# An attention and channel-mix kernel: transposes of exp(q) issued from SyncE, bo added earlier, the moments of u of block 1 taken later

## The chip, the cores and the metric

The kernel runs on the 8 cores of one Trainium2 chip. Every core computes one batch element with its own copy of the weights, and nothing is exchanged between cores. The time is the device time of the slowest core, in microseconds (us). Five engines run side by side in each core, each through its own list of instructions: PE (TensorE, matrix products), DVE (VectorE), ACT (ScalarE), POOL (GpSimd) and SP (SyncE, which here issues DMAs and nothing else). They wait for one another by semaphores.

## What is computed

x is 8 x 4096 x 1024, float32; N is 4096, D is 1024. The reference, cut to what matters:

```python
# layer 0, first half: attention with both softmaxes taken apart, so that it is linear in v
q = softmax(x @ Wq, axis=-1)            # over the features of a row
k = softmax(x @ Wk, axis=-2)            # over the 4096 rows, for each feature
ctx = (k.T @ (x @ Wv)) * 0.125
y = (q @ ctx) / 1024
h = layernorm(x + y @ Wo + bo)
# second half: channel mix
h_prev = h shifted down by one row
xr = mu_r * h + (1 - mu_r) * h_prev
xk = mu_k * h + (1 - mu_k) * h_prev
out = layernorm(h + sigmoid(xr @ W_r) * (square(relu(xk @ W_k)) @ W_v))
```

## The kernel before

The rows of x are handled in 8 blocks ("windows", NW = 8) of 512 rows (T); a block has four tiles of 128 rows (NT = 4, index t). Products are in bf16 with 128x512 of output per PSUM bank; there are eight banks, two to a pair.

**First phase, to about 292 us.** For each block, x Wk, a running softmax over the rows, and G = k.T x, which is collected in `g_acc`. The product of Wv and Wo (`p_product`, giving `p_sb`) is slipped in.

**Turn, about 292 to 352 us.** `g_acc` is scaled to `gs` (`g_scale`). PE computes x Wq for block 0, tile by tile (`q_tile(0, t)`, line 456). DVE takes the maximum of a row (`q_max`, line 813), ACT exp (`q_exp`, line 648), and then, in the same list of ACT, issues the DMA that transposes the 128x1024 bf16 tile `qn` into `qT` (line 651, semaphores `qtr[t]`). PE transposes `gs` (`g_transpose`, line 406; ACT and DVE copy it out in turns, `gt_evict`), and forms M = G Wv Wo in eight steps (`m_product(c)`, line 423, 16 matmuls each: half h = 0 is copied out by ACT, h = 1 by DVE, `m_evict`, lines 636 and 805). Step c waits for the copies of step c - 2, since there are two pairs of banks; step 1 also waits for the exp of all four tiles (`e.wait_ge(qex, 2 if c == 0 else 4)`), whose pair it writes. The change speaks of this product as the Wv Wo product.

In that time SP issues the loads of x for blocks 0, 1 and 2 into the three float32 buffers `xw` (`load_x`, line 209, four DMAs of 512 KB each). Blocks 0 and 1 go as soon as `gs` is scaled (`gsa`, `gsv` of 4), block 2 once `gs` has been transposed (`gtm` of 8). DVE adds the bias bo to the loaded x (`add_bo(w, t)`, line 819, which waits until all four tiles of its block have landed), for block 0 behind the last four `m_evict`.

**Second turn, about 352 to 412 us.** u = exp(q) M for block 0 (`u_tile(0, j)`, line 477; two halves for each tile, j = 0 to 7, banks 2 and 3). DVE scales u by 1/sum of exp and adds x (`u_tile` on DVE, line 833), takes the statistics for the layer norm (`bn_stats`, line 840), `moments1` (lines 848 and 852), POOL takes the power -0.5 (`rstd1`, line 301), and DVE applies it (`h_apply`, line 859). Meanwhile PE runs q of block 1 (`q_window(1)`). h is then transposed on PE in eight parts (`h_transpose(0, c)`, line 493, banks 0 and 1), ACT evicts each with the row shift (`h_evict`, lines 670 to 677), and DVE mixes it into `xr` and `xk` (`mix`, lines 870 and 872). Between these come the eight u tiles of block 1. `q_tile(w, 3)` uses the pair of `q_tile(w, 0)`, the one that u uses as well, so `u_tile(1, 0)` waits for the last exp of block 1.

**Blocks, from about 412 us.** For each block w: `kf_window(w)` (xk W_k, line 511; ACT takes relu, DVE the square, `kf_square`, line 879), u of block w + 1, then `c_tile(w, j)` with both products of the mix (lines 530 and 541), with the transposes of h of block w + 1 between them, and q of block w + 2 at the end. Outputs are normed on ACT (`out_apply`) and stored by SP (`store`, line 216), which then waits for the store and loads x for block w + 3. For block 0 there is no u between `kf_window` and `c_tile`, since u of block 1 has been done in the second turn.

The order on each engine is written out by hand: each of the five programs is a plain list of calls, so an instruction that waits holds up everything behind it in its list. Loads of xT for q (`load_xq`, line 295) are issued from POOL.

The lines that matter most, from ACT's program and from SP's:

```python
            e.activation(qn[t][:], pair(q_pair(t)), ACT.Exp, bias=nmx[w % 2][:, t:t + 1],
                         scale=1.0, accum_out=qs[w % 2][:, t:t + 1]).then_inc(qex, 1)
            e.wait_ge(qex, n + 1)
            e.dma_start_transpose(
...
        e.wait_ge(gsa, 4)
        e.wait_ge(gsv, 4)
        load_x(0)
        load_x(1)
        e.wait_ge(gtm, NCH)
        load_x(2)
```

Of the kernel before, what the change touches and what calls it, by code (L numbers as in the profile page):

```python
# [12 lines left out]
D = 1024  # L13
# [3 lines left out]
NW = N // T  # L17
# [9 lines left out]
def build_nc():  # L27
# [178 lines left out]
    def sync_program(e):  # L206
# [6 lines left out]
        def store(w):  # L213
            for t in range(NT):
# [10 lines left out]
                    ).then_inc(lsm, 16)  # L225

# [5 lines left out]
        load_x(2)  # L232
        for w in range(NW):
            store(w)
            if w + 3 < NW:
                e.wait_ge(sto[w % 3], 64 * (w // 3 + 1))
                load_x(w + 3)
# [88 lines left out]
    def tensor_program(e):  # L326
# [246 lines left out]
        q_window(1)  # L573
        h_transpose(0, 0)
        h_transpose(0, 1)
        for j in range(8):
            u_tile(1, j)
            if j < 6:
                h_transpose(0, 2 + j)
# [16 lines left out]
    def scalar_program(e):  # L596
# [42 lines left out]
        def q_exp(w, t):  # L639
# [4 lines left out]
            if t == 0 and w >= 1:  # L644
                e.wait_ge(umm, 8 * w)
            if w:
# [3 lines left out]
            e.wait_ge(qex, n + 1)  # L650
            e.dma_start_transpose(  # L651
                out=qT[:].rearrange("p (c n) -> p c n", c=8)[:, :, 128 * t:128 * (t + 1)],
                in_=qn[t][:]).then_inc(qtr[t], 16)
# [76 lines left out]
        q_window(1)  # L730
        h_evict(0, 0)
        h_evict(0, 1)
        for c in range(2, 8):
            h_evict(0, c)
# [18 lines left out]
    def vector_program(e):  # L753
# [72 lines left out]
        def u_tile(w, j):  # L826
# [8 lines left out]
            if h == 1:  # L835
                for g in range(2):
                    if j == 1 and g == 0 and w >= 1:
                        e.wait_ge(va1, NT * w)
                    e.wait_ge(uev, 8 * w + 2 * t + g + 1)
                    e.bn_stats(bs1[:, 6 * (2 * t + g):6 * (2 * t + g + 1)],  # L840
                               xw[w % 3][:, t * D + 512 * g:t * D + 512 * (g + 1)]).then_inc(vb1, 1)
# [33 lines left out]
        def kf_square(w, ms):  # L875
            for m in ms:
                e.wait_ge(kfr, 8 * w + m + 1)
                k = ka[:, m * T:(m + 1) * T]
                e.tensor_tensor(k, k, k, ALU.mult).then_inc(kas, 1)
                if 1 <= w < NW - 2 and 2 <= m < 6:  # L880
                    add_bo(w + 1, m - 2)
# [61 lines left out]
        for c in range(8):  # L943
            if c in (2, 4, 6):
                gt_evict(c + 1)
            m_evict(c)
            if c >= 4:
                add_bo(0, c - 4)
# [10 lines left out]
        add_bo(1, 0)  # L959
        for t in range(1, NT):  # L960
            q_max(1, t)
            add_bo(1, t)
        q_sums(1)
        e.wait_ge(lsm, 48)
        for j in range(8):
            mix(0, j)
            u_tile(1, j)
        moments1(1)
        for w in range(NW):
# [20 lines left out]
            kf_square(w, range(8))  # L990
            if 1 <= w < NW - 1:
# [70 lines left out]
```

## Time and profile before

| | us |
|---|---|
| median of 3 runs | 951.43 (950.12 to 951.53) |
| the profiled execution | 952.35 |
| its span on the slowest core (core 6), first to last instruction | 950.8 |
| spans of the eight cores | 940.6 to 950.8 |
| PE busy | 886.7 (93%) |
| DVE busy | 596.3 (63%) |
| ACT busy | 377.6 (40%) |
| POOL busy | 59.0 (6%) |

The profile is that of core 6. Busy times leave out DMA issues and waits. "PE 93%" is a share over all phases; the 40 slices of the page show 9 for nearly all slices, with a dip where M is formed and a smaller one in the second turn. In a timeline row stand the start, the duration, the engine, the line, the operation, out<-in with the shapes, and in brackets the idle time of the engine before it with what ended it. "ACTq", "SPq" and "POOLq" are DMA issues by those engines; their duration is the time in which the issuing engine was held, not that of the transfer. Rows of equal instructions in a line are merged (x8).

### The profile page before, as it was taken

How to read it: one execution, taken by the hardware profiler on the slowest of the kernel's cores; microseconds unless marked ns; L12 is line 12 of the kernel's file. 1: busy time of each engine (PE TensorE's matmuls, PEld its weight loads, DVE VectorE, ACT ScalarE, POOL GpSimd, SP SyncE). 2: the span in 40 equal slices, each digit the busy share in tenths (PEclk: the TensorE clock that was granted, in tenths of full speed). 3: DMA queues.
4: the chain of work that ended last, by engine and by line, in shares of the span. 5: the costliest groups of instructions: out<-in, count | busy, mean ns of one | idle time of the engine just before them, and what ended most of it. 6: DMA issues, size and time to landing. Idle time of an engine off the chain costs nothing.

```text
span 950.8 us, 13612 instructions; the slowest of 8 cores (940.6 to 950.8 us)
## 1 busy us (share of the span) xinstructions
PE 886.7 (93%) x4329; PEld 425.3 (45%) x4416; DVE 596.3 (63%) x1004; ACT 377.6 (40%) x825; POOL 59.0 (6%) x94
## 2 busy tenths in 40 slices
PE   5599999999999599699999999999999999989995
PEld 1244444444444244345445444444444444434442
DVE  0366660566665147657778767768777768776754
ACT  0334443444444121535335435444444443417442
POOL 5010010010000000000100000000000000010000
PEclk9899999999999799899999999999999999999998
DMA  9979999399332820400270280280180181012022
GB/s 123 144 104 163 126 141 154 54 142 150 61 39 68 198 88 17 73 1 1 46 220 1 35 232 1 31 235 2 23 223 21 18 192 58 12 34 90 1 89 89
DMA packets 73669, 83.20 MB, mean 88 GB/s; under 512 B 37632, under 2 KB 54016, under 8 KB 73600
## 3 DMA queue, kind: packets, MB, share of 16 engines
q0 software_dynamic: 28368, 39.85, 29.4%
q1 hardware_dynamic: 11440, 34.09, 10.0%
q10 hardware_dynamic: 33792, 8.39, 5.5%
q8 instruction: 37, 0.61, 0.3%
q14 instruction: 32, 0.26, 0.1%
HBM read 97.00 MB, written 16.78 MB: 120 GB/s over the span
## 4 chain that ended last, share of the span: by engine, by line
PE 82%; DVE 5%; issue 4%; ACTq 3%; DMA 2%; ACT 2%; POOL 1%; DVEq 0%; POOLq 0%
PE pd L511 11%; PE pd L374 11%; PE pd L477 11%; PE pd L346 10%; PE pd L541 10%; PE pd L530 10%; PE pd L456 9%; PE pd L493 3%; PE pd L389 3%; PE pd L423 3%; ACTq L651 2%; DMA wk_sb<-wk 2%; DVE xw L859 2%; PE pd L357 1%; ACT qn L648 1%
## 5 line engine op out<-in xcount | busy, mean ns | idle before, releaser
L374 PE MATMUL pd<-xn,kn 128*128 128x512 bf16 x498 | 120.7, 383 | 4.9 <-ACT kn L612 4.2
L477 PE MATMUL pd<-m_sb,qT 128*128 128x512 bf16 x503 | 115.7, 387 | 6.6 <-DVE xw L833 2.7
L541 PE MATMUL pd<-wv_sb,ka 128*128 128x512 bf16 x498 | 119.4, 379 | 0.7
L530 PE MATMUL pd<-wr_sb,xr 128*128 128x512 bf16 x502 | 119.1, 379 | 0.5
L511 PE MATMUL pd<-xk,wk_sb 128*128 128x512 bf16 x504 | 111.5, 379 | 2.1 <-DVE xk L872 1.7
L456 PE MATMUL pd<-wq_sb,xq 128*128 128x512 bf16 x498 | 110.4, 379 | 1.7 <-DVE xw L833 1.0
L346 PE MATMUL pd<-xt,wk_sb 128*128 128x512 bf16 x437 | 105.1, 379 | 0.6
L778 DVE SCALAR_TENSOR_TENSOR g_acc<-g_acc,al,pd 128x512 f32<-128x512 f32 x112 | 83.5, 747 | 14.8 <-PE pd L374 1.7
L701 ACT ACTIVATE th<-pd 128x512 f32<-128x512 f32 x64 | 38.4, 600 | 131.6 <-PE pd L530 131.6
L761 DVE TENSOR_REDUCE nmt<-pd 128x1 f32<-128x512 f32 x56 | 38.7, 691 | 80.4 <-PE pd L346 80.4
L612 ACT ACTIVATE kn<-pd 128x512 bf16<-128x512 bf16 x64 | 38.1, 598 | 111.6 <-PE pd L357 111.6
L477 PEld LDWEIGHTS pd<-m_sb,qT 128*128 128x128 bf16 x512 | 50.9, 100 | 67.8 <-issue 11.3
L511 PEld LDWEIGHTS pd<-xk,wk_sb 128*128 128x128 bf16 x512 | 50.0, 98 | 62.3 <-issue 2.2
L648 ACT ACTIVATE qn<-pd,nmx 128x1024 bf16<-128x1024 f32 x32 | 35.6, 1113 | 105.7 <-DVE nmx L813 91.9
L541 PEld LDWEIGHTS pd<-wv_sb,ka 128*128 128x128 bf16 x512 | 50.1, 98 | 60.5 <-issue 0.4
L456 PEld LDWEIGHTS pd<-wq_sb,xq 128*128 128x128 bf16 x512 | 49.9, 98 | 59.8 <-issue 1.5
L530 PEld LDWEIGHTS pd<-wr_sb,xr 128*128 128x128 bf16 x512 | 50.1, 98 | 50.8
L374 PEld LDWEIGHTS pd<-xn,kn 128*128 128x128 bf16 x512 | 47.8, 99 | 51.3 <-issue 6.0
L833 DVE SCALAR_TENSOR_TENSOR xw<-pd,rq,xw 128x512 f32<-128x512 f32 x64 | 47.6, 745 | 33.7 <-PE pd L477 33.4
L346 PEld LDWEIGHTS pd<-xt,wk_sb 128*128 128x128 bf16 x448 | 43.8, 98 | 52.6
L890 DVE SCALAR_TENSOR_TENSOR th<-th,pd 128x512 f32<-128x512 f32 x64 | 43.7, 684 | 32.6 <-PE pd L541 32.5
L870 DVE SCALAR_TENSOR_TENSOR xr<-pd,mur_sb,hr 128x512 bf16<-128x512 f32 x64 | 47.9, 748 | 23.4 <-ACT hk L677 23.4
(79 smaller groups left out, 967.5 us busy)
## 6 DMA issues: line engine op xcount, KB each, us to landing
xw<-x SPq DMA_DIRECT2D x32, 512.0 KB, 5.7
out<-xw SPq DMA_DIRECT2D x32, 512.0 KB, 3.4
xn<-x POOLq DMA_DIRECT2D x8, 1024.0 KB, 12.1
xq<-xT POOLq DMA_DIRECT2D x8, 1024.0 KB, 10.1
xt<-xT POOLq DMA_DIRECT2D x7, 1024.0 KB, 23.1
wk_sb<-wk POOLq DMA_DIRECT2D x8, 256.0 KB, 14.5
wavT_sb<-wavT POOLq DMA_DIRECT2D x1, 2048.0 KB, 24.8
wo_sb<-wo POOLq DMA_DIRECT2D x1, 2048.0 KB, 36.5
```

The costliest lines, as they stand in the source:

```text
L346: m = e.matmul(bank(k_bank(s)), wk[:, i * D + 128 * c:i * D + 128 * (c + 1)], xt[w % 2][:, i * T:(i + 1) * T], start=(i == 0), stop=(i == 7))
L374: m = e.matmul(bank(4 + 2 * (s % 2) + h), kn[s % 2][:, t * 128:(t + 1) * 128], xn[w % 2][:, t * D + 512 * h:t * D + 512 * (h + 1)], start= ...
L456: m = e.matmul(bank(q_pair(t) + h), xq[:, i * T + 128 * t:i * T + 128 * (t + 1)], wq[:, i * D + 512 * h:i * D + 512 * (h + 1)], start=(i = ...
L477: m = e.matmul(bank(2 + h), qT[:, d * T + 128 * t:d * T + 128 * (t + 1)], m_sb[:, d * D + 512 * h:d * D + 512 * (h + 1)], start=(d == 0), ...
L511: i = e.matmul(bank(kf_bank(m)), wk2[:, k * D + 128 * m:k * D + 128 * (m + 1)], xk[:, k * T:(k + 1) * T], start=(k == 0), stop=(k == 7))
L530: m = e.matmul(bank(4 + j % 2), xr[w % 2][:, k * T + 128 * t:k * T + 128 * (t + 1)], wr[:, k * D + 512 * h:k * D + 512 * (h + 1)], start=( ...
L541: m = e.matmul(bank(6 + j % 2), ka[:, k * T + 128 * t:k * T + 128 * (t + 1)], wv2[:, k * D + 512 * h:k * D + 512 * (h + 1)], start=(k == 0 ...
L648: e.activation(qn[t][:], pair(q_pair(t)), ACT.Exp, bias=nmx[w % 2][:, t:t + 1], scale=1.0, accum_out=qs[w % 2][:, t:t + 1]).then_inc(qex, 1)
L778: e.scalar_tensor_tensor(g, g, al[w % 2][:, c:c + 1], b, ALU.mult, ALU.add).then_inc(gac, 1)
L833: e.scalar_tensor_tensor(xs, bank(2 + h), rq[w % 2][:, t:t + 1], xs, ALU.mult, ALU.add).then_inc(uev, 1)
L870: e.scalar_tensor_tensor(xr[w % 2][:, c * T:(c + 1) * T], h, mur[:, c:c + 1], hr[c % 2][:, 0:T], ALU.mult, ALU.add)
L890: e.scalar_tensor_tensor(th[j % 4][:], th[j % 4][:], 1.0, bank(6 + j % 2), ALU.add, ALU.mult).then_inc(zt, 1)
```

## The change

1. The transposes of exp(q) leave ACT's list. SP issues them: those of block 0 ahead of the first loads of x, those of block 1 behind the load of block 2, and those of block w + 2 behind the store of block w - 1 and the load of block w + 2. The wait for `umm` (qT is free) goes with them; ACT keeps the wait for `qtr` (qn is free).
2. `add_bo(1, t)` leaves the second turn. Both blocks are now done while M is formed: block 0 from step 3 on, block 1 from step 4 on.
3. The statistics of u of block 1 (`u_stats(1, t)`) go from behind their u tiles into `kf_square(0)`, two for each of the squares 2 to 5, and `moments1(1)` follows the last square.
4. In the second turn, PE transposes the first parts of h (0 and 1) ahead of `q_tile(1, 3)`, and part 2 behind it; `mix(0, 0)` to `mix(0, 2)` go ahead of the u tiles on DVE, and ACT's evictions likewise.

The diff, cut to what is spoken of:

```diff
+        def transpose_q(w):
+            if w:
+                e.wait_ge(umm, 8 * w)
+            for t in range(NT):
+                e.wait_ge(qex, NT * w + t + 1)
+                e.dma_start_transpose(
+                    out=qT[:].rearrange("p (c n) -> p c n", c=8)[:, :, 128 * t:128 * (t + 1)],
+                    in_=qn[t][:]).then_inc(qtr[t], 16)
+
+        transpose_q(0)
 
         e.wait_ge(gsa, 4)
         e.wait_ge(gsv, 4)
@@ SP
         load_x(2)
+        transpose_q(1)
         for w in range(NW):
-            store(w)
-            if w + 3 < NW:
-                e.wait_ge(sto[w % 3], 64 * (w // 3 + 1))
-                load_x(w + 3)
+            if w:
+                store(w - 1)
+                if w + 2 < NW:
+                    e.wait_ge(sto[(w - 1) % 3], 64 * ((w - 1) // 3 + 1))
+                    load_x(w + 2)
+            if w + 2 < NW:
+                transpose_q(w + 2)
+        store(NW - 1)
@@ PE
-        q_window(1)
+        for t in range(3):
+            q_tile(1, t)
         h_transpose(0, 0)
         h_transpose(0, 1)
+        q_tile(1, 3)
+        h_transpose(0, 2)
         for j in range(8):
             u_tile(1, j)
-            if j < 6:
-                h_transpose(0, 2 + j)
+            if j < 5:
+                h_transpose(0, 3 + j)
@@ ACT, q_exp
-            if t == 0 and w >= 1:
-                e.wait_ge(umm, 8 * w)
...
-            e.wait_ge(qex, n + 1)
-            e.dma_start_transpose(
-                out=qT[:].rearrange("p (c n) -> p c n", c=8)[:, :, 128 * t:128 * (t + 1)],
-                in_=qn[t][:]).then_inc(qtr[t], 16)
@@ ACT
-        q_window(1)
+        for t in range(3):
+            q_exp(1, t)
         h_evict(0, 0)
         h_evict(0, 1)
+        q_exp(1, 3)
@@ DVE, u_tile
-            if h == 1:
-                for g in range(2):
...
+            if h == 1 and w != 1:
+                u_stats(w, t)
@@ DVE, kf_square
-                if 1 <= w < NW - 2 and 2 <= m < 6:
+                if w == 0 and 2 <= m < 6:
+                    u_stats(1, m - 2)
+                elif w < NW - 2 and 2 <= m < 6:
                     add_bo(w + 1, m - 2)
@@ DVE
             m_evict(c)
+            if 3 <= c < 7:
+                add_bo(0, c - 3)
             if c >= 4:
-                add_bo(0, c - 4)
+                add_bo(1, c - 4)
...
         h_apply(0)
-        add_bo(1, 0)
-        for t in range(1, NT):
-            q_max(1, t)
-            add_bo(1, t)
+        q_max(1, 1)
+        q_max(1, 2)
+        mix(0, 0)
+        mix(0, 1)
+        q_max(1, 3)
         q_sums(1)
-        e.wait_ge(lsm, 48)
+        mix(0, 2)
         for j in range(8):
-            mix(0, j)
             u_tile(1, j)
-        moments1(1)
+            if j < 5:
+                mix(0, 3 + j)
...
             kf_square(w, range(8))
+            if w == 0:
+                moments1(1)
```

Three places in the order of the instructions. Each row has the line number of its own kernel; the number of an instruction in the changed kernel is mostly 12 to 21 higher.

SP's list around the first loads. `xw_69`, `xw_70` and `xw_71` are the buffers of blocks 0, 1 and 2. Before:

```order
L224 DMA bo_b<-bo 128x1024
L209 DMA xw_69<-x 128x1024 x4
L209 DMA xw_70<-x 128x1024 x4
L209 DMA xw_71<-x 128x1024 x4
L216 DMA out<-xw_69 128x1024 x4
```

Now:

```order
L224 DMA bo_b<-bo 128x1024
L231 DMA_TRANSPOSE qT<-qn_81 128x8x128
L231 DMA_TRANSPOSE qT<-qn_82 128x8x128
L231 DMA_TRANSPOSE qT<-qn_83 128x8x128
L231 DMA_TRANSPOSE qT<-qn_84 128x8x128
L209 DMA xw_69<-x 128x1024 x4
L209 DMA xw_70<-x 128x1024 x4
L209 DMA xw_71<-x 128x1024 x4
```

The four transposes of block 0 stand ahead of the twelve loads, so each load now also waits for the exp of all four tiles.

DVE's list while M is formed: line 805 (now 819) copies the DVE half of a step, line 800 (now 814) a transposed part of G, line 819 (now 833) is `add_bo`. Before, from step 3 on:

```order
L805 CAST m_sb<-pd 128x512
L819 TENSOR_TENSOR xw_69<-xw_69,bo_b 128x1024
L805 CAST m_sb<-pd 128x512
L819 TENSOR_TENSOR xw_69<-xw_69,bo_b 128x1024
L800 COPY gt<-pd 128x8x128
L805 CAST m_sb<-pd 128x512
L819 TENSOR_TENSOR xw_69<-xw_69,bo_b 128x1024
```

Now, from step 3 on:

```order
L833 TENSOR_TENSOR xw_69<-xw_69,bo_b 128x1024
L814 COPY gt<-pd 128x8x128
L819 CAST m_sb<-pd 128x512
L833 TENSOR_TENSOR xw_69<-xw_69,bo_b 128x1024
L833 TENSOR_TENSOR xw_70<-xw_70,bo_b 128x1024
L819 CAST m_sb<-pd 128x512
L833 TENSOR_TENSOR xw_69<-xw_69,bo_b 128x1024
L833 TENSOR_TENSOR xw_70<-xw_70,bo_b 128x1024
L814 COPY gt<-pd 128x8x128
```

The additions for block 1 (`xw_70`) stand behind the copies of steps 4 to 7, and two of them stand ahead of the copy `gt` that step 7 of M reads.

PE's list in the second turn: line 456 (now 471) is q, 493 (508) the transposes of h, 477 (492) u. Before:

```order
L456 MATMUL pd<-wq_sb,xq 128x512 x64
L493 MATMUL pd<-id_f,xw_69 128x128 x8
L477 MATMUL pd<-m_sb,qT 128x512 x8
L493 MATMUL pd<-id_f,xw_69 128x128 x4
L477 MATMUL pd<-m_sb,qT 128x512 x8
```

Now:

```order
L471 MATMUL pd<-wq_sb,xq 128x512 x48
L508 MATMUL pd<-id_f,xw_69 128x128 x8
L471 MATMUL pd<-wq_sb,xq 128x512 x16
L508 MATMUL pd<-id_f,xw_69 128x128 x4
L492 MATMUL pd<-m_sb,qT 128x512 x8
```

Two parts of h are transposed a q tile sooner, and the third part ahead of the first u tile.

## Rows read from the trace of the kernel before

**Rows 1.** Waits of PE, whole span: total us, times, longest.
```profile
PE pd L423 <- ACT qn L648: 10.7, 1, 10.7
PE pd L493 <- DVE xk L872: 5.8, 3, 3.9
...
PE pd L493 <- DVE xw L859: 1.5, 5, 0.3
```

**Rows 2.** Timeline of ACT, 297 to 327 us.
```profile
306.74 13.62 ACTq L651 DMA_TRANSPOSE qT<-qn  x1
```

**Rows 3.** Timeline of PE, 300 to 353 us.
```profile
307.02 3.62 PE L423 MATMUL pd<-p_sb,gt 128*128 128x512 bf16 x15
310.47 0.61 PE L406 MATMUL pd<-id_b,gs 128*128 128x128 bf16 x8
321.81 6.37 PE L423 MATMUL pd<-p_sb,gt 128*128 128x512 bf16 x16 [10.73 <-ACT qn L648]
...
328.47 3.62 PE L423 MATMUL pd<-p_sb,gt 128*128 128x512 bf16 x16
```

**Rows 4.** Timeline of SP, 300 to 330 us: the loads of x, blocks 0 and 1.
```profile
301.44 4.94 SPq L209 DMA_DIRECT2D xw<-x  x8
```

**Rows 5.** Windows; the last three columns are granted clock, DMA share, GB/s.
```profile
316.00:321.00 5.00, 0.00 (x0) 0.00 (x0) 0.00 (x0) 0.54 (x1) 0.00 (x0) 0.50 1.05 279
```

**Rows 6.** Timeline of DVE: its half of step 3, and the first addition of bo.
```profile
336.09 0.69 DVE L805 CAST m_sb<-pd 128x512 bf16<-128x512 f32 x1 [3.21 <-PE pd L423]
...
340.60 1.22 DVE L819 TENSOR_TENSOR xw<-xw,bo_b 128x1024 f32<-128x1024 f32 x1
```

**Rows 7.** Tile xw on SP, 343 to 348 us: issue to landing, x of block 2.
```profile
DMA to landing us min/median/max: 4.7/6.0/7.2
```

**Rows 8.** Tile qT, transpose issued at 473.3 us beside an xq load: issue to landing.
```profile
DMA to landing us min/median/max: 8.5/8.5/8.5
```

**Rows 9.** Timeline of the second turn, core 6, all engines.
```profile
367.06 13.97 PE L456 MATMUL pd<-wq_sb,xq 128*128 128x512 bf16 x63 [1.00 <-DVE xw L833]
...
370.78 1.23 DVE L813 TENSOR_REDUCE nmx<-pd 128x1 f32<-128x1024 f32 x1 [2.07 <-PE pd L456]
...
372.21 1.11 ACT L648 ACTIVATE qn<-pd,nmx 128x1024 bf16<-128x1024 f32 x1 [22.10 <-DVE nmx L813]
...
382.68 1.11 ACT L648 ACTIVATE qn<-pd,nmx 128x1024 bf16<-128x1024 f32 x1 [1.48 <-DVE nmx L813]
...
384.03 1.89 PE L477 MATMUL pd<-m_sb,qT 128*128 128x512 bf16 x8 [2.12 <-ACT qn L648]
386.45 0.29 ACT L670 ACTIVATE hr<-hl,omr 128x1 f32<-128x1 f32 x1 [2.56 <-issue]
...
388.24 0.75 DVE L870 SCALAR_TENSOR_TENSOR xr<-pd,mur_sb,hr 128x512 bf16<-128x512 f32 x1 [4.08 <-ACT hk L677]
...
389.79 1.09 PE L493 MATMUL pd<-id_f,xw 128*128 128x128 f32 x4 [3.88 <-DVE xk L872]
...
411.61 13.97 PE L511 MATMUL pd<-xk,wk_sb 128*128 128x512 bf16 x63 [1.70 <-DVE xk L872]
```

**Rows 10.** Timeline of PE on core 5: q and kf of this turn.
```profile
364.53 13.97 PE L456 MATMUL pd<-wq_sb,xq 128*128 128x512 bf16 x64 [1.01 <-DVE xw L833]
...
388.65 0.60 PE L493 MATMUL pd<-id_f,xw 128*128 128x128 f32 x4
389.09 1.89 PE L477 MATMUL pd<-m_sb,qT 128*128 128x512 bf16 x8
...
406.12 13.97 PE L511 MATMUL pd<-xk,wk_sb 128*128 128x512 bf16 x64 [1.70 <-DVE xk L872]
```

**Rows 11.** Timeline of DVE: a pair of statistics, a square, h_apply.
```profile
395.07 1.28 DVE L840 BATCH_NORM_STATS2 bs<-xw 128x6 f32<-128x512 f32 x2
...
419.47 0.42 DVE L879 TENSOR_TENSOR ka<-ka 128x512 bf16<-128x512 bf16 x1 [1.30 <-ACT ka L691]
...
502.12 2.98 DVE L859 TENSOR_SCALAR xw<-xw,mv,rs 128x1024 f32<-128x1024 f32 x4 [1.26 <-POOL rs L301]
```

More of the change, by code:

```diff
@@ L834, in u_tile, with u_stats @@
                                    ALU.add).then_inc(uev, 1)
-            if h == 1:
-                for g in range(2):
[L837 to L841, printed above, removed]
+            if h == 1 and w != 1:
+                u_stats(w, t)
+        def u_stats(w, t):
+            for g in range(2):
+                if t == 0 and g == 0 and w >= 1:
+                    e.wait_ge(va1, NT * w)
+                e.wait_ge(uev, 8 * w + 2 * t + g + 1)
+                e.bn_stats(bs1[:, 6 * (2 * t + g):6 * (2 * t + g + 1)],
+                           xw[w % 3][:, t * D + 512 * g:t * D + 512 * (g + 1)]).then_inc(vb1, 1)
         def moments1(w):
```

## The prediction

> **What bounds the kernel now.** I read the busy times first: PE works for 93% of the span (the table above), so the time is PE's work plus its gaps. The list of what PE waited for comes next, since it says where gaps are to be had [rows 1]: one wait of 10.7 us at the M product on ACT's exp; 5.8 us at the transposes of h on DVE's mix; and from block 2 on only 1.5 us in five waits on `h_apply`. The blocks themselves therefore hold nearly nothing, and the change must earn its time in the two turns.
>
> The timelines say what the waits are. ACT issued the third transpose of block 0 at 306.74, and that issue held it for 13.62 us [rows 2]. Behind it in ACT's list stands the exp of tile 3, and step 1 of M waits for that exp. PE ended the transpose of `gs` near 310.92 and began step 1 at 321.81 [rows 3]. Nothing in the computation asks for this: the transposed tile is not read before u. What made the issue slow is seen on SP: from 301.44 it queued 4 MB of x [rows 4], and the DMA engines were full at 279 GB/s while PE and DVE stood still [rows 5]. The granted clock there is 0.50, so the matmuls after the gap ran at 1.2 instead of 2.4 GHz.
>
> In the second turn PE waits for a chain that alternates between engines. The last exp of block 1 begins at 382.68 and releases `u_tile(1, 0)` at 384.03; only then does ACT evict h (386.45), DVE mix (388.24), and PE transpose the third part (389.79) [rows 9].
>
> **The change, part by part. (a) Transposes to SP.** A matmul costs 0.2157 us (16 from 307.02 to 310.47 [rows 3]). The q product of tile 3 ends at 307.02. The maximum starts 0.27 behind its product (367.06 + 16 x 0.2157 = 370.51, against 370.78), the exp 1.43 behind the maximum's start (372.21), and PE is released 1.35 behind the exp's start (384.03 - 382.68) [rows 9]. So `qex` reaches 4 at 307.02 + 0.27 + 1.43 + 1.35 = 310.07, ahead of 310.92. The wait is gone: step 1 starts at 310.92, 10.89 earlier. Step 1 with its transpose took 328.47 - 321.81 = 6.66 us at the low clock; the step before took 310.92 - 307.02 = 3.90 [rows 3], so 2.76 more come back. **Gain 13.65 us**, on core 6.
>
> Elsewhere the move is worth nothing. ACT loses 32 issues from its list, but in the blocks PE waits for no exp [rows 1]. SP, which gets them, does nothing else but stores and loads: in the blocks a transpose is wanted during q, the next stores during the kf product behind it, and the load ahead of it belongs to the block before, so nothing is queued behind a wait that matters and I charge 0. Their cover is the kf product of 13.8 us (64 x 0.2157) that stands between q and u; even a transpose that takes 8.5 us [rows 8] costs nothing there. If that cover were gone, u would start late by the time to landing.
>
> **(b) x comes later, and is wanted earlier.** The loads now start behind the fourth transpose: about 310.0 + 1.3 = 311.3, not 301.44 [rows 4]. And M is 13.65 us earlier. `add_bo(0, 0)` stands behind DVE's half of step 3, at 336.09 + 0.6 - 13.65 = 323.0 [rows 6]. If block 0 lands later, DVE stands, and the `gt` copy for step 5 with it; there is 1.6 us of slack. Block 1 is wanted at 328.1 at the earliest, and at 329.0 without harm: from its arrival X on, DVE has three additions at 1.14 (1.22 busy, overlapped [rows 6]), one copy of M at 0.6, and the copy `gt` at 0.7 ahead of step 7, which should start at 333.9. So step 7 is late by X - 329.0.
>
> X is not in the trace. Lower bound: of block 2, loaded alone, the first DMA took 4.7 us to land, and the last, issued 1.3 later, 7.2 [rows 7]; so each further DMA adds 1.27, eight take 13.6, and X = 325. Upper bound: everything at the crowded rate of 279 GB/s [rows 5]. From 310 that is 4.19 MB of x, 1.05 MB of xq (issued at the same time as before) and 0.26 MB for the fourth transpose: 5.5 MB, 19.7 us, and up to 4 more until the last has landed: 333.7. I take **X = 331, a loss of 2 us**, nearer the crowded end, since the xq load does overlap here; the ends are 0 and 4.7.
>
> One row speaks against the new order on SP: a transpose issued beside an xq load took 8.5 us to land [rows 8]. In one queue the loads of x would begin only at 310.0 + 8.5 = 318.5; but then xq is done, and the lone transfer of 13.6 us, less some 1.6 of issue that is over by then, gives X = 330.5, the same sum. The Trainium skill's page "DMA: Bandwidth & Descriptors", section "Queues, rings and completion order", says that each DMA engine takes turns between rings by the packet, and consumes the descriptors within one ring in order. By that rule it is the 8.5 us that counts, x waiting behind the transpose; without it x would overlap from 313. Either way the loss stays between 1.5 and 3.
>
> Once it is late, DVE's lag is worked off in u of block 0, where it has two u tiles at 0.75 and a pair of statistics at 1.28 [rows 11] for every 3.45 us of PE.
>
> **(c) Eight parts of DVE work leave the second turn**: four additions at 1.22 [rows 6] and four pairs of statistics at 1.28 [rows 11]. The new chain, in core 6's old times: three q tiles to 377.41, two transposes at 0.44 [rows 10] to 378.3, the fourth tile to 381.75. ACT: exp of tile 2 at 377.68 + 1.43 = 379.1, free at 380.5, then `h_evict(0, 0)`; `mix(0, 0)` 1.79 after its start (388.24 - 386.45), at 382.25; PE's third transpose 1.55 after that, 383.8. `mix(0, 1)` is over at 385.2; then the maximum and exp of tile 3 (1.43 + 1.35): `u_tile(1, 0)` starts at 388.0. That is 4 us later than before. From there eight u tiles (13.8) and five transposes (2.2) run without waits, as DVE now has three operations of 0.75, overlapped to about 2.1 us, for each 2.17 us of PE (8 x 0.2157 + 0.44). kf starts at 404.0, 36.95 behind the start of q. Before it was 41.59 on core 5 and 44.55 on core 6 [rows 9, 10]. Core 5 shows its transposes at 0.60 where core 6 has 1.09, so the 2.96 between them is low clock. PE's gaps here stay alike (2.05 and 3.8 us against 2.12 and 3.88), so I let the low clock stay. **Gain 4.65 us**; up to 7.6 if it doesn't come.
>
> **(d) The statistics in kf of block 0.** A pair is 1.28 busy, and behind each square DVE stands idle for 1.30 [rows 11]: it just fits, as `add_bo` at 1.22 does in later blocks. `moments1(1)` then starts some 1.4 us into `c_tile` (relu and square of the last part); with some 2.0 us for moments and POOL (1.26 of it DVE's wait for POOL) and 2.98 of `h_apply`, as in block 2 [rows 11], it ends 6.4 us in, ahead of the transposes, which stand behind 32 matmuls, at 6.9. Cost 0, at most 0.4.
>
> **Sum**, against the profiled execution: 952.35 - 13.65 + 2.0 - 4.65 = 936.05. The profiled one stands 0.92 above the median of 951.43, so 935.1 for the median. I forecast **935.0 us**. A measurement of this kernel tells about 0.2%, 1.9 us, from no change.
>
> **The rivals.** *Clock comes back* (chance 0.20): the shorter second turn keeps the clock up, as on core 5, and x comes in time. That is another 2.96 + 2.0: 930.0 to 932. For it: core 5 shows none now [rows 10]. Against: the slowest of eight cores counts, and the gaps are as long.
>
> *x later than thought, or a longer chain* (0.09): X at 333.7 costs 2.7 more, and a gap of that kind may bring the low clock to M (2.8 again), or the alternating chain loses another handover. 937.5 to 940.5. In the profile, DVE would wait for a DMA at line 833 of the changed kernel.
>
> *The gain is only an issue time* (0.05). The skill's same page, in "Issuing engines are not separate DMA queues", holds that issuing from several engines saves only the time to initiate the DMA, usually small. In this trace that time is 13.62 us [rows 2]. As a mechanism of this kernel it would be that the contention moves: the fourth transpose, issued at 310 beside xq, lands so late that u of block 0 waits. It is read 10.4 us after u starts (its old start less 11.65), near 350.8, so it must take over 40 us, against 8.5 [rows 8], and part (a) falls by what it exceeds; 940 to 948.
>
> *Slower than before* (0.03): DVE holds the M product for x. The place is `add_bo(1, 0)`, the price one for one from X = 329.0 on, and it decides once it has eaten 18.3 us, at X = 347.3. That asks for 36 us from issue to landing, where the crowded rate gives 22.4. Result, with a low clock behind such a gap: 952 to 956.
>
> **How the numbers follow.** The forecast's own case has 0.63 (932.5 to 937.5, from a loss at x of 0 to 4 and half of the clock's loss either way). With the clock rival and the late x rival the range 929.5 to 940.5 leaves out 0.08 and the tails of those cases, together under 2 in 10. Faster 0.96, the same 0.01, slower 0.03.
>
> **What would show it.** (a) No DMA issue in ACT's timeline, no gap over 1 us at the M product on ACT's exp, clock 1.00 there. (b) DVE waits 1 to 4 us for `xw<-x` at the first addition of block 1, and step 7 of M is late by as much. (c) From the start of q of block 1 to kf 37 us on a core without low clock, 38.5 to 40.4 with it; `u_tile(1, 0)` 20.9 us after q's start. (d) No wait of PE on `h_apply` in block 0, and block pitch as before. I am wrong in kind if M still has a gap of 5 us or more, or if the blocks get longer.

## The result, and the profile after

The changed kernel takes 0.9877 of the time of the kernel before, [0.985, 0.9903], against 950.77 us here: some 939.1 us. A second measurement gave 938.74 us beside 951.39, ratio 0.9871 [0.9855, 0.9887]. The forecast was 935.0 us. Times, ratios and rows here leave out executions in which one group of cores ran at a lower granted clock than the rest for a long stretch, as in the first profile of this kernel (0.81 over its first 300 us on core 5), so the rows below are those of the second measurement, whose slowest core is core 5, and e12, of which two executions are left, has no ratio.

The waits of PE, whole span (total us, times, longest), to be laid beside [rows 1]:

```profile
PE pd L438 <- DVE gt L814: 4.3, 2, 3.2
...
PE pd L492 <- ACT qn L664: 3.4, 1, 3.4
...
PE pd L508 <- DVE xk L889: 1.6, 1, 1.6
PE pd L508 <- DVE xw L876: 1.5, 5, 0.3
```

The 10.7 us at the M product are gone. What came in their place is the first line: M now waits twice for a copy of `gt` by DVE. The timeline of DVE in M says why:

```profile
320.83 0.69 DVE L819 CAST m_sb<-pd 128x512 bf16<-128x512 f32 x1 [3.21 <-PE pd L438]
326.16 1.23 DVE L833 TENSOR_TENSOR xw<-xw,bo_b 128x1024 f32<-128x1024 f32 x1 [4.64 <-DMA xw<-x]
327.30 0.69 DVE L814 COPY gt<-pd 128x1024 bf16<-128x1024 bf16 x1
...
333.65 1.23 DVE L833 TENSOR_TENSOR xw<-xw,bo_b 128x1024 f32<-128x1024 f32 x1 [3.94 <-DMA xw<-x]
```

DVE stands for x twice: 4.64 us for block 0 and 3.94 us for block 1. The copy that PE needs stands right behind the first addition. PE, same core:

```profile
305.41 3.62 PE L438 MATMUL pd<-p_sb,gt 128*128 128x512 bf16 x16
...
328.24 5.30 PE L438 MATMUL pd<-p_sb,gt 128*128 128x512 bf16 x16 [3.17 <-DVE gt L814]
...
338.60 3.61 PE L438 MATMUL pd<-p_sb,gt 128*128 128x512 bf16 x16 [1.16 <-DVE gt L814]
343.15 13.97 PE L492 MATMUL pd<-m_sb,qT 128*128 128x512 bf16 x64 [0.94 <-DVE m_sb L819]
358.13 10.52 PE L471 MATMUL pd<-wq_sb,xq 128*128 128x512 bf16 x48 [1.00 <-DVE xw L847]
...
374.58 0.63 PE L508 MATMUL pd<-id_f,xw 128*128 128x128 f32 x4 [1.60 <-DVE xk L889]
378.65 3.57 PE L492 MATMUL pd<-m_sb,qT 128*128 128x512 bf16 x8 [3.44 <-ACT qn L664]
...
397.50 2.75 PE L526 MATMUL pd<-xk,wk_sb 128*128 128x512 bf16 x12
```

The late copy costs 3.17 and 1.16 us of waiting, and 1.7 more by a step that runs at the low clock (5.30 us for the 16 matmuls that take 3.62 elsewhere). In the second turn there are two gaps ahead of the first u product, 1.60 and 3.44, and its 8 matmuls take 3.57 us instead of 1.89: low clock again.

Where x was meanwhile, in windows (the last three columns are granted clock, DMA share, GB/s):

```profile
308.00:312.00 4.00, 4.00 (x26) 2.11 (x25) 0.69 (x1) 2.31 (x5) 0.00 (x0) 1.00 0.88 100
312.00:316.00 4.00, 4.00 (x26) 2.02 (x24) 1.29 (x2) 0.60 (x1) 0.00 (x0) 1.00 1.06 113
316.00:320.00 4.00, 4.00 (x26) 2.10 (x25) 0.69 (x1) 1.62 (x2) 0.00 (x0) 1.00 1.21 232
320.00:324.00 4.00, 4.00 (x26) 2.03 (x25) 0.69 (x1) 0.60 (x1) 0.00 (x0) 1.00 1.01 399
324.00:328.00 4.00, 1.07 (x11) 0.63 (x9) 1.84 (x3) 1.02 (x1) 0.00 (x0) 1.00 1.00 284
```

The DMA engines are about as full from 308 to 316 as later, but move 100 to 113 GB/s: the load of xq, issued at 306.1, and the fourth transpose are in flight then. Only from 320, when both have landed, is 399 GB/s reached, and 284 in the 4 us behind. The load of xq took 12.6 us to land, the fourth transpose 11.3 us, and the eight loads of x 11.9 to 16.8 us:

```profile
DMA to landing us min/median/max: 11.3/11.3/11.3
```

```profile
DMA to landing us min/median/max: 11.9/12.8/16.8
```

These two are the tiles qT (issue at 308.3) and xw (issues at 310.0 to 316.8) on SP. For everything that follows I read four lengths from PE's timelines: from the first matmul of M to that of u, from the first matmul of q of block 1 to `u_tile(1, 0)`, from the same to kf, and from M to kf. In the rows above they are 37.74 (343.15 - 305.41), 20.52, 39.37 and 92.09. Ahead of M and behind kf the kernels are alike: kf to the end is 537.5 to 539.6 us in every one of them. The table has the ranges over the eight cores; times are medians.

| kernel | M to u | q to u(1,0) | q to kf | M to kf | us | ratio |
|---|---|---|---|---|---|---|
| before | 41.6–45.1 | 17.0 | 41.6–44.6 | 99.6–104.6 | 951.4 | |
| changed | 35.0–37.9 | 20.5 | 38.3–39.4 | 88.9–92.1 | 938.7 | 0.9871 |
| e1 | 31.4 | 16.8 | 39.6–40.3 | 86.0–86.7 | 934.1 | 0.9821 |
| e2 | 40.4–43.8 | 22.1–22.8 | 41.3–42.1 | 96.7–100.1 | 948.6 | 0.9971 |
| e3 | 31.4 | 17.0 | 43.1–44.8 | 89.5–91.2 | 938.7 | 0.9864 |
| e5 | 33.6–36.8 | 20.5 | 39.1–39.7 | 89.0–92.6 | 939.9 | 0.9883 |
| e6 | 31.6 | 20.5 | 39.0–39.7 | 85.6–86.2 | 934.5 | 0.9822 |
| e7 | 34.7–37.1 | 18.1–18.5 | 34.6–36.2 | 85.9–87.9 | 935.4 | 0.9830 |
| e8 | 35.2–40.1 | 20.5 | 39.9–40.7 | 90.8–95.6 | 940.3 | 0.9886 |
| e9 | 31.6 | 18.1–18.5 | 34.6–36.2 | 81.1–82.8 | 929.7 | 0.9775 |
| e10 | 31.6 | 18.1–18.5 | 36.2–37.9 | 82.7–84.4 | 932.0 | 0.9798 |
| e11 | 31.4 | 19.2–19.7 | 37.2–38.7 | 83.6–85.0 | 931.1 | 0.9786 |
| e12 | 31.6 | 17.7 | 34.1–35.8 | 80.7–82.4 | | |

### The profile page after: what moved, and what is told of

Same layout as the page of the kernel before. It is cut to its first block, busy times and chain, and to the rows that moved or that the text cites. A ratio compares the mean times of both kernels' runs of the same rounds, so it can differ in the third digit from the quotient of the medians.

```text
span 991.5 us, 13698 instructions; the slowest of 8 cores (961.2 to 991.5 us)
## 1 busy us (share of the span) xinstructions
PE 950.3 (96%) x4416; PEld 441.1 (44%) x4416; DVE 597.5 (60%) x1004; ACT 378.3 (38%) x825; POOL 60.7 (6%) x94
## 4 chain that ended last, share of the span: by engine, by line
PE 90%; DVE 4%; issue 2%; DMA 2%; POOL 1%; ACT 1%; ACTq 0%; DVEq 0%; POOLq 0%
PE pd L389 14%; PE pd L361 12%; PE pd L526 11%; PE pd L471 11%; PE pd L492 11%; PE pd L556 9%; PE pd L545 9%; PE pd L404 3%; PE pd L438 3%; PE pd L508 3%; DMA wk_sb<-wk 2%; PE pd L372 2%; DVE xw L876 1%; PE pd L347 1%; POOL rs L316 1%
## 5 line engine op out<-in xcount | busy, mean ns | idle before, releaser
L389 PE MATMUL pd<-xn,kn 128*128 128x512 bf16 x512 | 146.4, 439 | 4.2 <-ACT kn L630 4.2
L361 PE MATMUL pd<-xt,wk_sb 128*128 128x512 bf16 x448 | 127.2, 436 | 0.0
L471 PE MATMUL pd<-wq_sb,xq 128*128 128x512 bf16 x512 | 115.3, 386 | 1.0 <-DVE xw L847 1.0
L792 DVE SCALAR_TENSOR_TENSOR g_acc<-g_acc,al,pd 128x512 f32<-128x512 f32 x112 | 83.6, 747 | 36.7 <-PE pd L389 36.6
L775 DVE TENSOR_REDUCE nmt<-pd 128x1 f32<-128x512 f32 x56 | 38.7, 692 | 107.0 <-PE pd L361 107.0
L389 PEld LDWEIGHTS pd<-xn,kn 128*128 128x128 bf16 x512 | 53.2, 109 | 64.8 <-issue 64.7
L361 PEld LDWEIGHTS pd<-xt,wk_sb 128*128 128x128 bf16 x448 | 48.7, 109 | 68.6 <-issue 68.6
L471 PEld LDWEIGHTS pd<-wq_sb,xq 128*128 128x128 bf16 x512 | 50.7, 99 | 61.7 <-issue 10.7
L847 DVE SCALAR_TENSOR_TENSOR xw<-pd,rq,xw 128x512 f32<-128x512 f32 x64 | 47.6, 745 | 31.7 <-PE pd L492 31.4
L909 DVE SCALAR_TENSOR_TENSOR th<-th,pd 128x512 f32<-128x512 f32 x64 | 43.8, 685 | 30.3 <-PE pd L556 30.1
## 6 DMA issues: line engine op xcount, KB each, us to landing
xt<-xT POOLq DMA_DIRECT2D x7, 1024.0 KB, 17.8
wavT_sb<-wavT POOLq DMA_DIRECT2D x1, 2048.0 KB, 23.5
```

The source lines that it names most:

```text
L361: m = e.matmul(bank(k_bank(s)), wk[:, i * D + 128 * c:i * D + 128 * (c + 1)], xt[w % 2][:, i * T:(i + 1) * T], start=(i == 0), stop=(i == 7))
L389: m = e.matmul(bank(4 + 2 * (s % 2) + h), kn[s % 2][:, t * 128:(t + 1) * 128], xn[w % 2][:, t * D + 512 * h:t * D + 512 * (h + 1)], start= ...
L471: m = e.matmul(bank(q_pair(t) + h), xq[:, i * T + 128 * t:i * T + 128 * (t + 1)], wq[:, i * D + 512 * h:i * D + 512 * (h + 1)], start=(i = ...
L775: e.tensor_reduce(nmt[:, s % 2:s % 2 + 1], bank(k_bank(s)), AX.X, ALU.max, negate=True).then_inc(vmx, 1)
L792: e.scalar_tensor_tensor(g, g, al[w % 2][:, c:c + 1], b, ALU.mult, ALU.add).then_inc(gac, 1)
L847: e.scalar_tensor_tensor(xs, bank(2 + h), rq[w % 2][:, t:t + 1], xs, ALU.mult, ALU.add).then_inc(uev, 1)
```

## The experiments

**e1: of the change, only the transposes on SP.** Everything on PE, DVE and in the order of ACT's compute is that of before; SP's program and ACT's `q_exp` are those of the change.

```diff
-            e.wait_ge(qex, n + 1)
-            e.dma_start_transpose(
...
+        transpose_q(0)
         e.wait_ge(gsa, 4)
         e.wait_ge(gsv, 4)
         load_x(0)
```

> The kernel before with the transposes of exp(q) issued by SP alone; bo, statistics and the order of the second turn stay as before. Theory (the issue on ACT was the stall): the gap of 10.7 us at the M product goes with its low clock, 11 to 13.6 us; x is first wanted 4 us later than in the full change, so DVE waits for x at most 1 us; and in the second turn the last transpose no longer stands between the exp and the eviction of h on ACT (386.45 moves to 384.0), another 2.3 us. 936 to 939, as fast as the whole change or faster. Rival (the gain needs the whole change, since x comes late and DVE is still full in the second turn): 941 to 945.

Measured 934.12 us, 0.9821 [0.9806, 0.9836]: faster than the whole change, and than the 936 to 939 expected. M to u is 31.41 on all cores. x is as late here as in the whole change (SP issues it from 311.90), but the additions of block 0 begin a step later and those of block 1 stay in the second turn, so DVE waits only 0.9 us for it (core 2). What became of the long wait is seen on ACT, core 2, at the exp of tiles 2 and 3:

```profile
304.77 1.11 ACT L662 ACTIVATE qn<-pd,nmx 128x1024 bf16<-128x1024 f32 x1 [1.78 <-DVE nmx L823]
...
308.67 1.11 ACT L662 ACTIVATE qn<-pd,nmx 128x1024 bf16<-128x1024 f32 x1 [2.70 <-DVE nmx L823]
```

Nothing stands between them; before, it was the issue of 13.62 us [rows 2]. And the second turn, where the prediction had charged the move at nothing, ACT at the last exp:

```profile
368.93 1.11 ACT L662 ACTIVATE qn<-pd,nmx 128x1024 bf16<-128x1024 f32 x1 [1.73 <-DVE nmx L823]
369.94 0.19 ACT L662 ACTIVATION_READ_ACCUMULATOR qn<-pd,nmx 128x1 f32 x1
370.03 0.28 ACT L680 ACTIVATE hr<-hl,omr 128x1 f32<-128x1 f32 x1
```

The eviction of h begins 1.10 us behind the start of the exp; before it began 3.77 behind it (386.45 - 382.68), with "2.56 <-issue" in its bracket [rows 9]: it stood behind an issue here too. PE's gap ahead of the third transpose of h shrinks with it, from 3.88 us to 1.21:

```profile
370.27 1.89 PE L493 MATMUL pd<-m_sb,qT 128*128 128x512 bf16 x8 [1.96 <-ACT qn L662]
373.37 0.63 PE L509 MATMUL pd<-id_f,xw 128*128 128x128 f32 x4 [1.21 <-DVE xk L882]
...
379.23 0.63 PE L509 MATMUL pd<-id_f,xw 128*128 128x128 f32 x4 [1.34 <-DVE xk L882]
```

On seven of the eight cores no row of this turn is longer than its full-clock length, and q to kf is 39.56. Before it was 41.59 on core 5, which showed no low clock either [rows 10]: so the move of the issues gives 2.03 us here, about the 2.3 expected, and on the other cores also the low clock that followed the longer gap, up to 2.96 us. PE still waits for DVE for 1.34 us at every second of the later transposes (here at 379.23 and 385.09) and 1.7 at kf. The statistics stand in DVE's list between these steps; that they are the cause is not shown by this run, and e8 and e10 price them.

**e2: the change, with the transposes left to ACT.** The reverse: DVE's and PE's new order with SP and `q_exp` of before.

```diff
-        transpose_q(0)
...
+            e.wait_ge(qex, n + 1)
+            e.dma_start_transpose(
```

> The changed kernel with the transposes back on ACT, and SP's list as before. Theory: the gap at the M product is back at 8 to 11 us, x is there when DVE wants it, and the second turn gains 3 to 4 us (three issues of 1.25 stand in ACT's chain again): 946 to 948.5. Rival (the stall on ACT depends on the later work as well): 943 or less.

Measured 948.56 us, 0.9971 [0.9961, 0.9981]: the moved DVE work gives 2.8 us when ACT still issues. The wait at M is back:

```profile
PE pd L423 <- ACT qn L651: 9.1, 1, 9.1
...
PE pd L493 <- DVE xk L880: 3.2, 1, 3.2
...
PE pd L477 <- ACT qn L651: 3.0, 1, 3.0
```

**e3: the kernel before, with x held back.** ACT issues the transposes as before; SP waits for the four exp of block 0 ahead of the loads.

```diff
+        e.wait_ge(qex, 4)
         e.wait_ge(gsa, 4)
         e.wait_ge(gsv, 4)
         load_x(0)
```

> The kernel before with one wait added: SP issues the loads of x for blocks 0 and 1 only when all four exps of block 0 are done. The transposes stay on ACT. Theory (the issue is slow because the loads of x crowd the DMA engines): each issue on ACT takes 1.3 to 2 us, the gap at the M product is gone, 939 to 941; the second turn stays as before. Rival (a transposing issue is slow on ACT whatever is in flight, and only SP can take it): the gap stays, 950 to 952.

Measured 938.67 us, 0.9864 [0.9846, 0.9882]. With no x ahead of them in the queues the same issues on ACT are short, in its timeline:

```profile
302.10 1.25 ACTq L652 DMA_TRANSPOSE qT<-qn  x1
...
305.70 1.25 ACTq L652 DMA_TRANSPOSE qT<-qn  x1
...
309.55 1.92 ACTq L652 DMA_TRANSPOSE qT<-qn  x1
```

M to u is 31.41 as in e1. So it was the 4 MB of x queued ahead that made the issue last 13.62 us, and a single wait would have bought the first turn's whole gain. The 4.5 us between e3 and e1 are the second turn (43.1 to 44.8 against 39.6 to 40.3), where e3 still has ACT's issues in front of the evictions. PE at the third transpose of h there:

```profile
376.02 1.09 PE L494 MATMUL pd<-id_f,xw 128*128 128x128 f32 x4 [4.09 <-DVE xk L873]
```

**e4: the changed kernel once more**, unedited, for a second measurement and the profile above.

> The changed kernel once more, on the chip of the three others: 938 to 940, with DVE waiting 3 to 5 us for x at the additions of bo and step 7 of M late by 2 to 4 us.

Measured 938.74 us; see the result.

**e5: the last two additions of block 1 behind M.**

```diff
-            if c >= 4:
-                add_bo(1, c - 4)
+            if c >= 6:
+                add_bo(1, c - 6)
+        add_bo(1, 2)
+        add_bo(1, 3)
```

> The changed kernel, with the last two bo tiles of block 1 put behind the M evictions, so that none waits for a tile of x(1) inside M. Theory: x(1) is what holds M, since DVE waits for it ahead of an M eviction; then the 3.6 to 6.5 us between the first M step and u(0) that the changed kernel loses go away, M to u(0) comes back to about 31.4 us, and the time is about 934 to 935 us (ratio 0.982 to 0.983). Rival: it is the DVE time of the eight bo tiles in M (8 x 1.2 us) and not the wait; then nothing changes, 938.7 us. Second rival: x(0) is late too; then M to u(0) stays over 33 us.

Measured 939.88 us, 0.9883 [0.9869, 0.9896]: nothing gained. The theory that x of block 1 is what holds M falls; the second rival holds. DVE on core 5:

```profile
327.56 1.22 DVE L833 TENSOR_TENSOR xw<-xw,bo_b 128x1024 f32<-128x1024 f32 x1 [5.04 <-DMA xw<-x]
...
343.01 3.49 DVE L833 TENSOR_TENSOR xw<-xw,bo_b 128x1024 f32<-128x1024 f32 x3
```

It still waits 5.04 us for block 0. M to u is 1.1 to 1.4 us shorter, but three additions now stand ahead of the first u tile on DVE, and u to q is 16.16 us instead of 14.98: what M gained, u gave back.

**e6: the loads of x ahead of the transposes on SP.**

```diff
-        transpose_q(0)
-
         e.wait_ge(gsa, 4)
         e.wait_ge(gsv, 4)
         load_x(0)
         load_x(1)
+        transpose_q(0)
```

> The changed kernel, with SP issuing the loads of x(0) and x(1) ahead of the first four transposes of exp(q). Theory: x lands as early as in the kernel before, so M takes about 31.4 us; the transposes are starved as in the kernel before and land about 325 us, which is before the first u product needs them (M ends at about 338 us), and ACT no longer stands behind their issue. About 934 to 936 us (ratio 0.982 to 0.984), by 3 to 5 us below the changed kernel. Rival: the starved transposes reach into the end of M and hold u(0); then 937 to 940 us.

Measured 934.5 us, 0.9822 [0.9808, 0.9835], and M to u is 31.59 on all cores. SP, core 1:

```profile
300.39 4.99 SPq L209 DMA_DIRECT2D xw<-x  x8
305.49 21.88 SPq L231 DMA_TRANSPOSE qT<-qn  x4
```

and the transposes on tile qT:

```profile
DMA to landing us min/median/max: 3.5/9.5/20.6
```

The transposes starve behind x as in the kernel before, up to 20.6 us, and hold their issuer for 21.88 us in all. But the issuer is SP, which has nothing else to do, and they have landed long before u at 339.23. Here x is as early as in the kernel before, and the wait at M is gone all the same: it is the issue on ACT, and not the time of x, that held M, which e1 with its late x could not tell apart. This is the step from the changed kernel that costs one moved line and returns 4.2 us.

**e7: the last row maximum ahead of the two mix steps.**

```diff
         q_max(1, 2)
+        q_max(1, 3)
         mix(0, 0)
         mix(0, 1)
-        q_max(1, 3)
```

> The changed kernel, with the row maximum of the last q tile of block 1 put ahead of the two mix steps on DVE. Theory: ACT's wait for that exp, 3.4 us ahead of u(1), is set by this maximum; u(1) starts 2 to 3 us sooner and the time is 936 to 937 us (ratio 0.984 to 0.985). Rival: ACT's eviction of h(0,0) and h(0,1) stands ahead of the exp and sets it; then the time stays within 0.5 us of the changed kernel, 938.7 us.

Measured 935.41 us, 0.983 [0.9817, 0.9844], more than expected. PE on core 5:

```profile
375.58 0.63 PE L508 MATMUL pd<-id_f,xw 128*128 128x128 f32 x4 [2.79 <-DVE xk L889]
376.04 1.89 PE L492 MATMUL pd<-m_sb,qT 128*128 128x512 bf16 x8
```

The two gaps of 1.60 and 3.44 us have become one of 2.79, and the 8 matmuls behind it take 1.89 us. `u_tile(1, 0)` comes 2.0 to 2.4 us sooner, and from there to kf it is 16.45 us on three cores (0, 4 and 5), without low clock, and 17.6 to 18.1 on the others, against 17.8 to 18.9 in the changed kernel. Together q to kf is 34.6 to 36.2 against 38.3 to 39.4.

**e8: the statistics back.** The bn_stats of block 1 behind its u tiles, its moments ahead of the first kf window.

```diff
-            if h == 1 and w != 1:
+            if h == 1:
                 u_stats(w, t)
...
-                if w == 0 and 2 <= m < 6:
-                    u_stats(1, m - 2)
...
+        moments1(1)
         for w in range(NW):
```

> The changed kernel, with the bn_stats of block 1 back behind its u tiles and its moments behind the last of them, ahead of the first kf window. Theory of the prediction: these hold DVE for some 5 to 9 us in the second turn and the move is worth 2.5 to 5 us, so the time is 941 to 944 us. Rival, from the run with the transposes alone on SP, which took only 2 us less from q(1) to kf with a lot more on DVE: the move is worth under 1.5 us, 938.5 to 940 us.

Measured 940.29 us, 0.9886 [0.9871, 0.9901]; q to kf 39.9 to 40.7 against 38.3 to 39.4, so the move is worth 1.3 to 1.6 us. The intervals of the two ratios overlap; it is the lengths that show it. That is far from the 2.5 to 5 us of the theory and at the edge of the rival's "under 1.5".

**e9: e6 and e7 together.**

> The changed kernel with both mends: SP issues the loads of x(0) and x(1) ahead of the transposes of exp(q), and the last row maximum of block 1 stands ahead of the first two mix steps. Theory: the two holds lie in different turns and add up. The first mend gave 31.59 us from M to u(0), the second 34.5 to 36.2 us from q(1) to the first kf window, so with 14.98 us between them M to kf is 81.1 to 82.8 us against 85.95 us of the run with the transposes alone on SP; that is 3 to 5 us below its 934.1 us: 929.5 to 931.5 us, ratio 0.977 to 0.979. Rival: with M shorter the second turn meets another late input and only one of the two counts; then 933 to 934.5 us.

Measured 929.66 us, 0.9775 [0.9762, 0.9788]: the two gains add up, and this version beats the kernel before, the change and e1. Seven cores still show a gap of 2.8 us followed by low clock, core 0:

```profile
370.79 0.63 PE L507 MATMUL pd<-id_f,xw 128*128 128x128 f32 x4 [2.80 <-DVE xk L888]
...
373.81 1.06 PE L507 MATMUL pd<-id_f,xw 128*128 128x128 f32 x4
```

**e10 and e11: e9 with the statistics back (as in e8), and e9 with the additions of block 1 back between the row maxima.** The edit of e11:

```diff
         h_apply(0)
-        q_max(1, 1)
-        q_max(1, 2)
-        q_max(1, 3)
+        add_bo(1, 0)
+        for t in range(1, NT):
+            q_max(1, t)
+            add_bo(1, t)
```

> The kernel with both mends, with the bn_stats of block 1 back behind its u tiles and its moments ahead of the first kf window. It prices the move of the moments where nothing else holds the second turn: by the prediction DVE then sets the pace of the u tiles, 3 gaps of 1.34 us and 1.7 us at the first kf window as in the run with the transposes alone on SP, so 2.5 to 5.5 us above the kernel with both mends. Rival: it is worth under 1.5 us, as in the changed kernel, where it was 1.3 us from q(1) to kf.

> The kernel with both mends, with the four bo tiles of block 1 back between the row maxima of the second turn (the four of block 0 stay in M). It prices the move of bo by itself: 4 x 1.14 us of DVE ahead of the first mix step. If DVE's line sets the first u product of block 1, it costs 2.5 to 4.6 us; if ACT's and TensorE's do, under 1 us.

Measured 932.0 us, 0.9798 [0.9783, 0.9812], and 931.1 us, 0.9786 [0.9773, 0.9799]. Both intervals overlap with that of e9, so again the lengths decide. By the slowest core M to kf grows from 82.80 to 84.4 in e10, and in e11 to 85.0 on one core and 83.5 to 83.8 on the others. So in an order where nothing else holds this turn, the statistics are worth about 1.6 us, between the theory and the rival, and the additions 0.7 to 1.0 us on seven cores, as the rival had it, and 2.2 on one. In e10 the price shows at the end of u, on core 0:

```profile
380.45 0.63 PE L507 MATMUL pd<-id_f,xw 128*128 128x128 f32 x4 [0.19 <-DVE xk L888]
...
386.25 3.86 PE L491 MATMUL pd<-m_sb,qT 128*128 128x512 bf16 x16 [1.08 <-DVE xw L846]
```

The gaps of 1.34 us of e1 are gone although the statistics are back: in the new order three parts are mixed ahead of the first u tile, and I take it, without a run for it, that this lead takes up most of the delay.

**e12: e9 with the first mix in DVE's idle time**, and `h_evict(0, 0)` ahead of the third exp on ACT.

```diff
         q_max(1, 2)
-        q_max(1, 3)
         mix(0, 0)
+        q_max(1, 3)
         mix(0, 1)
```

> The kernel with both mends, with h_evict(0,0) ahead of the third exp of block 1 on ACT and mix(0,0) ahead of the last row maximum on DVE, where DVE stands idle for 3.1 us. The h transpose (0,2), which closes a gap of 2.8 us on TensorE ahead of the first u product, can then start up to 2.8 us sooner, and the product itself 0.6 us sooner, when the last exp ends. Theory: what is left to win is the length of that gap and the low clock that follows it, 1.7 us on 7 of the 8 cores; M to kf comes down from 82.80 to 80.5 to 81.2 us, and the time to 927.5 to 928.5 us. Rival: the third exp, 1.5 us later, holds the bank of the last u tiles or its transposes arrive late; then the time stays at 929.7 us or rises by 1 us.

Measured 929.36 and 929.76 us, without a ratio, beside 929.66 for e9, so no gain over e9 can be shown and the 927.5 to 928.5 expected did not come. In the profile the transpose of h closes up and the gap moves to the product, `u_tile(1, 0)`, on core 3:

```profile
368.69 0.60 PE L507 MATMUL pd<-id_f,xw 128*128 128x128 f32 x4
371.68 1.89 PE L491 MATMUL pd<-m_sb,qT 128*128 128x512 bf16 x8 [2.39 <-ACT qn L663]
```

M to kf is 80.7 to 82.4 against 81.1 to 82.8, with low clock on five cores instead of seven. By the slowest core that is 0.4 us, too little for a time to show. The product now waits for the last exp, as its row says.

## Why the prediction was right or wrong

The direction and the order of size held: 12.7 us gained (951.39 to 938.74), 16.3 forecast. The measured time lies inside the range, but not in the forecast's own case (932.5 to 937.5, chance 0.63): it lies where the prediction had put its late-x rival (937.5 to 940.5, chance 0.09). And it came so near only because a gain that was charged at nothing and a credit that did not come nearly cancel, as (a) and (c) show. That is luck.

**(a) The first wait: right, to the tenth.** Core 6 was to gain 13.65 us; M to u there was 45.06 us before and is 31.41 in e1, 13.65 less; e6 has 31.59 with x early. Only the sign "clock 1.00 there" failed in the changed kernel, where the waits of (b) brought a step at the low clock on four cores. But "elsewhere the move is worth nothing" was wrong. The list of waits, read for PE's waits on exp, has no place for a wait on ACT's eviction that stands behind an issue; the bracket "2.56 <-issue" in [rows 9] had it. By e1 the second turn shrinks from 44.55 to 39.56 on core 6, with none of the moved DVE parts in place. That only the time of issue is saved was given 0.05 as a mechanism of this kernel. As a mechanism it is what the runs show: the transposes in e6 landed up to 20.6 us after their issue, as late as before (20.1 us for the one issued at 306.74), and the time saved at the issuer, with the low clock that had followed the waits, was the whole gain, 17.3 us in e1. What did not come is the rival's price, since no u waited for a transpose. The Trainium skill says that issuing from several engines saves only a time "which is usually small relative to the DMA itself" ("DMA: Bandwidth & Descriptors", "Issuing engines are not separate DMA queues"). The trace agrees with the "only"; small it was not here, 13.62 of 20.1 us.

**(b) x late: the term that was mis-sized.** The prediction took X = 331 and a loss of 2 us, at most 4.7. In its reckoning of time (M 1.61 us later than here) x of block 1 was there at 333.65 + 1.61 = 335.3, beyond its upper bound of 333.7. And x of block 0 was there at 326.16 + 1.61 = 327.8 against a deadline of 324.6 (323.0 and 1.6 of slack); the prediction had named this wait but worked out no time of landing for it and charged nothing. It is the larger of the two, 4.64 us on DVE and 3.17 on PE.

Why X came out too early: xq, the fourth transpose and the start of x together moved only 100 to 113 GB/s until 316, where the prediction had counted with 279 at the slowest [rows 5]; once x was alone, 279 was not far off (399, then 284). And the transpose took 11.3 us to land, not 8.5 [rows 8]. By the Trainium skill ("DMA: Bandwidth & Descriptors", "Queues, rings and completion order") each DMA engine takes the descriptors of one ring in order, and the prediction had worked out a path by it, with x waiting behind the transpose. The windows fit that path, since 399 GB/s begin as the transpose lands, at 308.3 + 11.3 = 319.6; but xq lands at 306.1 + 12.6 = 318.7, so they do not single it out. e3 has the transpose in ACT's queue and x in SP's. There, on core 2, the landings of the last three transposes and of the eight loads of x (issues at 309.7 to 316.7) were:

```profile
DMA to landing us min/median/max: 3.1/3.1/23.5
```

```profile
DMA to landing us min/median/max: 12.3/15.8/17.5
```

With no transpose ahead of it in its queue x was there no sooner: 316.7 + 17.5 - 309.7 = 24.5 us from the first issue to the last landing, against 316.8 + 16.8 - 310.0 = 23.6 in the changed kernel. So x would have been late either way; what the place in the queue changed is the transpose, 11.3 us instead of 23.5.

The loss against e1 is 3.6 to 6.5 us. It takes the late x and the earlier additions together: e1 has x as late and the additions where they were, e6 has the additions forward and x early, and neither shows the loss. e5 shows that block 0 was the one to look at.

**(c) The second turn: the length right, the credit wrong.** Forecast were 36.95 us from q to kf without low clock, 38.5 to 40.4 with it, and `u_tile(1, 0)` 20.94 behind q; measured 38.3 to 39.4, with some low clock on every core, and 20.5. The gaps it forecast, 2.05 and 3.8 us, were 1.60 and 3.44. But 4.3 to 5.0 us of the step against core 6 belong to (a), as e1 shows with 39.56. The rearrangement itself gave 0.2 to 1.3 us. It took the statistics (1.6 us, e10) and the additions (0.7 to 2.2, e11) out, and lost about as much by a maximum behind two mix steps: the gap of 3.44 us and the low clock behind it, which e7 takes back by 3.2 us.

**(d) Statistics in kf: right.** DVE on core 5 fits each pair behind a square, and `h_apply` ends at 414.68 + 2.98 = 417.66, 6.3 us behind the start of `c_tile` and ahead of the transposes of h, which begin at 418.22 (6.4 and 6.9 were forecast); PE's waits on it are those of before, five times 0.3 (`PE pd L508 <- DVE xw L876` above, [rows 1]).

```profile
403.99 1.28 DVE L857 BATCH_NORM_STATS2 bs<-xw 128x6 f32<-128x512 f32 x2
405.37 0.42 DVE L896 TENSOR_TENSOR ka<-ka 128x512 bf16<-128x512 bf16 x1
...
414.68 2.98 DVE L876 TENSOR_SCALAR xw<-xw,mv,rs 128x1024 f32<-128x1024 f32 x4 [1.29 <-POOL rs L316]
```

```profile
411.32 1.89 PE L545 MATMUL pd<-wr_sb,xr 128*128 128x512 bf16 x8
...
418.22 1.04 PE L508 MATMUL pd<-id_f,xw 128*128 128x128 f32 x8
```

**The sum.** The slowest core decides, and it is another one now: from M to kf 104.59 us on core 6 before and 92.09 on core 5 after, 12.5 less where 16.3 was forecast. On core 5 (b) is 6.3 instead of 2.0, and q to kf 39.37 where 44.55 - 4.65 = 39.90 was forecast: -4.3 + 0.5 is the difference of 3.8. The term that was mis-sized is therefore (b), with 6.3 us where 2.0 were charged, and the two errors in the second turn hide each other.

What stays open is why the low clock follows a gap of 2.8 us on seven cores in e9 and not on the eighth, and on five cores in e7, and whether e12 is faster than e9; no run settles either.

## What to carry to other kernels

A DMA issue is an instruction of the engine that makes it: where much is queued ahead, it can last long, and everything behind it in that engine's list waits. So give issues that can starve to an engine without compute, and look for "<-issue" in the brackets of every consumer, not only of the one that ends the longest wait. Before work that waits for a load is moved forward, take the time of landing with all that is in flight beside it, in whichever queue, at the rate that this mix gets and not at the rate of another, and do so for the first load that is wanted as well as for the last. When one change has several parts, run the simplest part alone: here it was better than the whole, and two moved lines of the rest were worth 9 us.

## What the runs showed of the hardware

The time in which a transpose holds its issuer is not a property of the instruction: 1.25 us alone (e3), 13.62 behind 4 MB of plain loads [rows 2], 21.88 for four of them in e6. A long landing alone does not hold the issuer: the fourth transpose of e3, issued at 309.55 just ahead of x, took 23.5 us to land and held ACT for 1.92. The landing went from 3.0 to 3.1 us (the first three in the changed kernel) to 11.3 beside one load of xq, and to 20.6 (e6) and 23.5 (e3) beside x as well. Full DMA engines moved 100 to 113 GB/s with a transpose, xq and the first of x in flight, and 399 and then 284 GB/s with x alone.
